# Filler products on TensorE, smaller first loads, the norms' floor as a max over pairs, two banks for the last output products, and new instruction lists

### What is the reference?

```python
def attn(x, wq, bq, wk, bk, wv, bv, wo, bo):         # one head of 64, causal
    q, k, v = x @ wq + bq, x @ wk + bk, x @ wv + bv
    w = softmax(q @ k.T / 8 + upper_triangle * -1e11)
    return (w @ v) @ wo + bo

def layer(x, wqkv, qs, ksc, wo, lg, lb, w1, b1, w2, b2):   # two of them
    h = shift_token(x)                               # second half of a row comes from the row before
    q, k, v = split(h @ wqkv)                        # 8 heads of 64
    q, k = rotary_xpos(l2norm(q) * qs, l2norm(k) * ksc)
    o = local_attention(q, k, v)                     # own and previous window of 128 tokens
    x = x + o @ wo
    h = layernorm(shift_token(x)) * lg + lb
    a, g = split(h @ w1 + b1)                        # 682 each
    return x + (a * gelu(g)) @ w2 + b2

x = layernorm(x + attn(x, ...))
x = layernorm(x + layer(layer(x, ...), ...))
# l2norm(t) = t / clip(norm(t), 1e-12)
```

### Which lines change?

- TensorE gets 14 calls of `stay_busy` with two 128x128 products of zeros each, whose result nobody reads: four ahead of the first transposes, two behind them, five ahead of the first scores, and three between later steps. They write the bank `py`.
- `bqk` is loaded with `wqk` in one transfer; `bvo`, `tab_scale` and `b2` come from DRAM already repeated for 128 partitions instead of being broadcast; of the causal mask only the last 128 columns are loaded (64 KB instead of 512 KB) and GpSimd zeroes the rest.
- The list of loads changes: `wqk` ahead of `wv`, `bvo` fourth after x's second part, x's third and fourth parts and `wo` ahead of the mask and the tables.
- `clip` takes the maximum of each sum of squares and its floor as a `tensor_reduce` over pairs, where one number of each pair is set once by GpSimd.
- The last two tiles' `narrow` become `narrow_last`: the two tiles interleaved in two banks, each chunk after its own wait.
- The lists of all five engines are reordered throughout.

```diff
         def load_wqk():
-            sp.dma_start(wqk_s[:], wqk).then_inc(w_in, 16)
-            sp.dma_start(bqk_s[:], bqk).then_inc(w_in, 16)
+            sp.dma_start(wqk_b[:], wqk).then_inc(w_in, 16)
...
         def load_bvo():
-            sp.dma_start(bvo_s[:], bvo.partition_broadcast(P)).then_inc(bvo_in, 16)
+            sp.dma_start(bvo_s[:], bvo).then_inc(bvo_in, 16)
         def load_cmask():
-            sp.dma_start(cm[:], cmask).then_inc(cm_in, 16)
+            sp.dma_start(cm[:, S - P:], cmask).then_inc(cm_in, 16)
...
             for layer, to in enumerate((tsc0, tsc1)):
-                sp.dma_start(to[:], tab_scale[layer].partition_broadcast(P)).then_inc(tab_in, 16)
+                sp.dma_start(to[:], tab_scale[:, layer]).then_inc(tab_in, 16)
...
-            for layer in range(DEPTH):
-                sp.dma_start(b2_s[:, layer], b2[layer].partition_broadcast(P)).then_inc(shared_in, 16)
+            sp.dma_start(b2_s[:], b2).then_inc(shared_in, 16)
...
     def on_gpsimd(pool):
+        pool.memset(zeros[:], 0.0).then_inc(s_zeros, 1)
...
+        def zero_cmask():
+            pool.memset(cm[:, 0:S - P], 0.0).then_inc(s_cm0, 1)
...
     def on_tensor(pe):
+        def stay_busy(n):
+            if n == 0:
+                pe.wait_ge(s_zeros, 1)
+            for _ in range(2):
+                pe.matmul(py[:, 0:P], zeros[:], zeros[:], start=True, stop=True)
...
+        pool.memset(ss[:], NORM_FLOOR).then_inc(pool_floor, 1)
...
-            dve.tensor_reduce(ss[:, n * H:(n + 1) * H], sq[:, n * H:(n + 1) * H], AX.X, ALU.add)\
+            dve.tensor_reduce(ss[:, n * H:(n + 1) * H, 0], sq[:, n * H:(n + 1) * H], AX.X, ALU.add)\
...
-            dve.tensor_scalar(rt[:, n * H:(n + 1) * H], ss[:, n * H:(n + 1) * H], NORM_FLOOR, None, ALU.max)\
+            dve.tensor_reduce(rt[:, n * H:(n + 1) * H], ss[:, n * H:(n + 1) * H], AX.X, ALU.max)\
...
-            dve.tensor_tensor(x_new_rows[:, e.window], p_mix[:, 0:E], x_new_rows[:, e.window], ALU.add).then_inc(dve_x, 1)
+            bank = p_val if e.g == TILES - 1 else p_mix
+            dve.tensor_tensor(x_new_rows[:, e.window], bank[:, 0:E], x_new_rows[:, e.window], ALU.add).then_inc(dve_x, 1)
...
+        def narrow_last(f):
+            tiles = ((p_mix, 0), (p_val, P))
+            for n in range(HF):
+                pe.wait_ge(dve_gT, f.done(HF + 1, n + 1))
+                for bank, c0 in tiles:
+                    three_pass(pe, bank[:, 0:E], (gT_h[:, n, c0:c0 + P], gT_l[:, n, c0:c0 + P]),
+                               (w2[0][:, n], w2[1][:, n]), n == 0, False)
+            pe.wait_ge(dve_gT, f.done(HF + 1, HF + 1))
+            for bank, c0 in tiles:
+                pe.matmul(bank[:, 0:E], gT_h[:, HF, c0:c0 + P], w2[0][:, HF], start=False, stop=False)
+                pe.matmul(bank[:, 0:E], gT_l[:, HF, c0:c0 + P], w2[0][:, HF], start=False, stop=True).then_inc(pe_w2, 1)
...
     a.load_x(1)
-    a.load_wv()
     a.load_wqk()
     t.load_weights("q", 0, 0)
+    a.load_wv()
+    a.load_bvo()
     t.load_weights("k", 0, 0)
+    a.load_x(3)
+    a.load_x(2)
+    a.load_wo()
     a.load_cmask()
     a.load_tables()
-    a.load_bvo()
-    a.load_wo()
+    t.first_row(T(0))
     t.load_weights("v", 0, 0)
...
+    a.stay_busy(0)
+    a.stay_busy(1)
+    a.stay_busy(2)
+    a.stay_busy(3)
     a.turn_x(0)
     a.turn_x(1)
+    a.stay_busy(4)
+    a.stay_busy(5)
     a.project_qk(0)
     a.project_v(0)
+    a.stay_busy(6)
+    a.stay_busy(7)
+    a.stay_busy(8)
+    a.stay_busy(9)
+    a.stay_busy(10)
     a.scores(0)
...
-    t.narrow(T(14))
-    pe.wait_ge(t_read.dve_x, 15)
-    t.narrow(T(15))
+    t.narrow_last(Q(7))
```

More of the change, by code:

```diff
@@ L454, in output @@
             pe.matmul(py[:, 0:E], zT[0:rows, j % 2], wo_s[0:rows], start=True, stop=True).then_inc(p_y, 1)
-        return calls(turn_x, project_qk, project_v, scores, turn_probs, values, output)
+        return calls(stay_busy, turn_x, project_qk, project_v, scores, turn_probs, values, output)
     read = namedtuple("Read", "xT_done qh_done ql_done kh_done kl_done v_done pT_done s_low zT_done y_done")(
@@ L1520, in order_on_gpsimd @@
-    t.inverse_norms(T(14), 1)
-    t.normalise(T(12), 1)
-    t.k_scaled(T(14))
-    t.inverse_std(T(10))
+    t.normalise(T(11), 0)
+    t.inverse_norms(T(12), 0)
+    t.inverse_std(T(9))
+    t.normalise(T(11), 1)
+    t.normalise_mixed(T(11))
+    t.q_sum(T(13))
+    t.weights_low("w1", 1, 0)
+    t.weights_low("w1", 1, 1)
+    t.normalise(T(12), 0)
+    t.inverse_norms(T(13), 0)
+    t.q_sum(T(14))
+    t.rope_table_again(7)
+    t.k_sum(T(14))
+    t.inverse_norms(T(14), 1)
+    t.inverse_std(T(10))
@@ L2102, in order_on_vector @@
-    t.k_sin(T(2), 0)
-    t.k_sin(T(2), 1)
+    t.q_sin(T(2), 0)
+    t.q_sin(T(2), 1)
+    t.x_low(T(3))
+    t.inverse_sums(T(0), 1)
+    t.q_cos(T(2))
     t.least_of(T(1), 0)
-    t.q_cos(T(2))
-    t.x_low(T(3))
     t.least_of(T(1), 1)
+    t.norms(T(2), 0)
     t.least_of(T(1), 2)
     t.least_of(T(1), 3)
-    t.norms(T(2), 0)
+    t.clip(T(2), 0)
     t.weights_low("wo", 0, 0)
+    t.x_low(T(4))
     t.least_of(T(1), 4)
+    t.inverse_sums(T(1), 0)
     t.least_of(T(1), 5)
-    t.clip(T(2), 0)
@@ L2115, in order_on_vector @@
-    t.q_sin(T(3), 0)
     t.least_of(T(1), 6)
     t.least_of(T(1), 7)
-    t.q_sin(T(3), 1)
-    t.inverse_sums(T(1), 0)
+    a.inverse_sum(5)
     t.k_cos(T(3))
+    t.norms(T(3), 1)
     t.k_sin(T(3), 0)
     t.k_sin(T(3), 1)
+    t.inverse_sums(T(1), 1)
+    t.clip(T(3), 1)
     t.k_low(T(2))
+    t.q_low(T(2))
     a.least(6)
-    t.inverse_sums(T(1), 1)
-    a.inverse_sum(5)
-    t.q_low(T(2))
-    t.norms(T(3), 1)
+    t.o_low(T(0))
+    t.q_sin(T(3), 0)
+    t.least_of(T(2), 0)
+    t.q_sin(T(3), 1)
@@ L2145, in order_on_vector @@
-    t.middle(T(0))
-    t.least_of(T(2), 6)
-    a.inverse_sum(6)
-    t.clip(T(3), 0)
+    t.least_of(T(2), 7)
+    t.clip(T(3), 0)
+    a.inverse_sum(6)
+    a.inverse_sum(7)
+    a.y_sum(5)
+    a.statistics(5)
+    t.k_low(T(3))
+    a.variance(5)
+    t.o_low(T(1))
+    t.inverse_sums(T(2), 1)
+    t.k_cos(T(4))
+    a.normed(5)
+    t.norms(T(4), 1)
+    t.middle(T(1))
     t.k_sin(T(4), 0)
     t.k_sin(T(4), 1)
-    t.least_of(T(2), 7)
-    t.k_low(T(3))
-    a.inverse_sum(7)
-    t.norms(T(4), 1)
@@ L2251, in order_on_vector @@
     t.normed(T(2))
-    t.norms(T(7), 1)
     t.middle(T(3))
@@ L2387, in order_on_vector @@
     t.gated_low(Q(2), 2)
+    t.norms(T(10), 0)
+    t.h_affine(Q(3))
     t.least_of(T(9), 4)
+    t.inverse_sums(T(9), 0)
+    t.gated(Q(2), 3)
     t.least_of(T(9), 5)
-    t.gated(Q(2), 3)
-    t.norms(T(10), 0)
     t.gated(Q(2), 4)
+    t.x_low(T(11))
+    t.least_of(T(9), 6)
+    t.gated_low(Q(2), 3)
+    t.gated(Q(2), 5)
+    t.q_low(T(10))
+    t.gated_low(Q(2), 4)
+    t.gated_low(Q(2), 5)
     t.clip(T(10), 0)
-    t.gated_low(Q(2), 3)
-    t.x_low(T(11))
-    t.inverse_sums(T(9), 0)
-    t.gated(Q(2), 5)
     t.k_low(T(10))
-    t.least_of(T(9), 6)
     t.least_of(T(9), 7)
-    t.h_low(Q(3))
-    t.q_low(T(10))
+    t.q_sin(T(11), 0)
+    t.norms(T(11), 1)
+    t.clip(T(11), 1)
     t.k_cos(T(11))
@@ L2546, in order_on_vector @@
     t.least_of(T(14), 3)
-    t.statistics(T(11))
-    t.q_cos(T(15))
+    t.o_low(T(12))
+    t.h_affine(Q(5))
+    t.norms(T(15), 1)
+    t.clip(T(15), 1)
     t.gated_low(Q(4), 2)
-    t.normed(T(11))
+    t.gated(Q(4), 3)
+    t.gated(Q(4), 4)
     t.norms(T(15), 0)
-    t.least_of(T(14), 4)
-    t.h_affine(Q(5))
-    t.gated(Q(4), 3)
-    t.o_low(T(12))
-    t.least_of(T(14), 5)
-    t.q_low(T(15))
-    t.least_of(T(14), 6)
+    t.middle(T(12))
+    t.gated_low(Q(4), 3)
+    t.gated_low(Q(4), 4)
     t.h_low(Q(5))
     t.inverse_sums(T(14), 0)
-    t.gated(Q(4), 4)
-    t.middle(T(12))
-    t.gated_low(Q(4), 3)
+    t.least_of(T(14), 4)
     t.gated(Q(4), 5)
+    t.least_of(T(14), 5)
+    t.least_of(T(14), 6)
     t.least_of(T(14), 7)
+    t.gated_low(Q(4), 5)
+    t.statistics(T(12))
+    t.clip(T(15), 0)
     t.k_low(T(15))
-    t.clip(T(15), 0)
-    t.gated_low(Q(4), 4)
+    t.q_low(T(15))
     t.inverse_sums(T(14), 1)
-    t.gated_low(Q(4), 5)
+    t.o_low(T(13))
+    t.x_new(T(8))
+    t.gated(Q(5), 0)
     t.least_of(T(15), 0)
@@ L2670, in order_on_tensor @@
     a.scores(1)
+    a.stay_busy(11)
     pe.wait_ge(a_read.s_low, 1)
     a.scores(2)
-    pe.wait_ge(a_read.s_low, 2)
-    a.scores(3)
     pe.wait_ge(a_read.ql_done, 1)
@@ L2677, in order_on_tensor @@
     a.turn_probs(0, 0)
-    a.turn_probs(1, 0)
+    pe.wait_ge(a_read.s_low, 2)
+    a.scores(3)
     pe.wait_ge(a_read.v_done, 1)
     a.values(0)
+    a.turn_probs(1, 0)
+    pe.wait_ge(a_read.s_low, 3)
+    a.turn_x(2)
     pe.wait_ge(a_read.pT_done, 1)
@@ L2710, in order_on_tensor @@
     t.project_v(T(0))
+    pe.wait_ge(t_read.dve_xT, 2)
+    a.output(3)
     pe.wait_ge(a_read.xT_done, 3)
@@ L2780, in order_on_tensor @@
     a.scores(6)
-    pe.wait_ge(a_read.zT_done, 5)
-    t.values(T(0), 0)
     t.values(T(0), 1)
@@ L2789, in order_on_tensor @@
```

(133 more changed lines are left out.)

1485 lines of the change are left out of this document (713 added, 772 removed).

### What does the profiler show before the change?

One profiled execution on the slowest core, in us unless ns is written; L12 is line 12 of the kernel. 1 busy time (PEld: TensorE's weight loads), 2 busy tenths in 40 slices (PEclk: granted clock), 3 DMA queues, 4 the chain that ended last, 5 costly groups with the idle time before them and its releaser, 6 DMA issues.

```text
span 369.9 us, 8281 instructions; the slowest of 8 cores (361.8 to 369.9 us)
## 1 busy us (share of the span) xinstructions
PE 335.7 (91%) x2724; PEld 290.0 (78%) x2724; DVE 289.3 (78%) x824; ACT 284.1 (77%) x666; POOL 269.0 (73%) x282
## 2 busy tenths in 40 slices
PE   2788899899999999999999999899799999999873
PEld 1556687688887988988898789788688799999772
DVE  0368999888899988878979977985597977866464
ACT  2456567997878998998889989895999999853350
POOL 0077879899999898889767878696798868723313
PEclk9859999999999999999999999999899999999998
DMA  6970106002021058100030010007111210000001
GB/s 165 272 220 3 28 3 184 2 2 66 10 82 41 2 149 218 29 0 8 3 94 2 0 31 3 7 7 215 35 57 33 64 25 15 11 21 24 16 14 57
DMA packets 13246, 20.50 MB, mean 55 GB/s; under 512 B 2466, under 2 KB 7956, under 8 KB 13076
## 3 DMA queue, kind: packets, MB, share of 16 engines
q1 hardware_dynamic: 13204, 19.98, 19.8%
HBM read 13.68 MB, written 1.05 MB: 40 GB/s over the span
## 4 chain that ended last, share of the span: by engine, by line
PE 44%; DVE 16%; ACT 15%; issue 9%; DMA 9%; SPq 3%; POOL 2%; DVEq 1%; ACTq 0%; POOLq 0%
PE p_pair L156 8%; PE p_pair L158 6%; PE p_pair L157 6%; ACT prob L862 4%; DMA w_as_it_came<-in_w_all 4%; PE p_values L1201 4%; DMA a_bvo<-in_bvo 3%; PE p_mixed L156 3%; PE p_mixed L157 3%; PE p_mixed L158 3%; DVE prob L1015 2%; PE p_values L445 2%; PE p_turn L1182 2%; DMA x_mid_and_shifted<-x_mid_and_shifted 1%; PE p_turn L1162 1%
## 5 line engine op out<-in xcount | busy, mean ns | idle before, releaser
L862 ACT ACTIVATE prob<-prob,least 128x256 f32<-128x256 f32 (+1 forms) x128 | 62.4, 490 | 2.7 <-DVE least L1015 2.2
L1015 DVE CUSTOM_DVE_ANT_0 prob<-p_pair,mask,inv_norm 128x256 f32<-128x256 f32 (+1 forms) x128 | 55.2, 457 | 7.4 <-PE p_turn L1182 5.9
L730 POOL TENSOR_TENSOR inv_norm<-norm_clipped,minus_half 128x8 f32<-128x8 f32 x32 | 53.2, 1661 | 10.5 <-DVE norm_clipped L991 9.9
L156 PE MATMUL p_pair<-hT_h,w_h 128*128 128x256 f32 (+1 forms) x176 | 51.8, 294 | 3.0 <-DVE hT_l L1071 1.6
L158 PE MATMUL p_pair<-hT_h,w_l 128*128 128x256 f32 (+1 forms) x176 | 49.7, 282 | 0.0
L157 PE MATMUL p_pair<-hT_l,w_h 128*128 128x256 f32 (+1 forms) x176 | 49.6, 282 | 0.0
L156 PE MATMUL p_pair<-wqkv_h,xT_h 128*128 128x512 f32 x96 | 41.2, 429 | 5.8 <-DVE gated L1080 1.7
L157 PE MATMUL p_pair<-wqkv_l,xT_h 128*128 128x512 f32 x96 | 37.9, 395 | 0.0
L158 PE MATMUL p_pair<-wqkv_h,xT_l 128*128 128x512 f32 x96 | 37.8, 393 | 0.0
L156 PEld LDWEIGHTS p_pair<-hT_h,w_h 128*128 128x128 f32 (+1 forms) x176 | 33.2, 189 | 4.2 <-issue 2.0
L157 PEld LDWEIGHTS p_pair<-hT_l,w_h 128*128 128x128 f32 (+1 forms) x176 | 33.3, 189 | 0.1
(11 more groups left out here) (161 smaller groups left out, 1167.0 us busy)
## 6 DMA issues: line engine op xcount, KB each, us to landing
v_prev_first<-v_own_first SPq DMA_DIRECT2D x32, 128.0 KB, 2.5
wqkv_as_it_came<-in_w_all SPq DMA_DIRECT2D x6, 512.0 KB, 8.3
w_as_it_came<-in_w_all SPq DMA_DIRECT2D x4, 704.0 KB, 6.9
w_as_it_came<-in_w_all SPq DMA_DIRECT2D x2, 640.0 KB, 3.9
x_rows<-in_x SPq DMA_DIRECT2D x4, 256.0 KB, 9.3
rope_tab<-in_tab_base SPq DMA_DIRECT2D x1, 1024.0 KB, 10.1
wo_as_it_came<-in_w_all SPq DMA_DIRECT2D x2, 512.0 KB, 8.4
rope_tab<-in_tab_base SPq DMA_DIRECT2D x2, 512.0 KB, 4.5
```

What stands on the lines that cost most here:

```text
L156: pe.matmul(out, lh, rh, start=start, stop=False)
L730: pool.tensor_tensor(r[:, t.slot(2), heads], rt[:, heads], half[:, heads], ALU.pow).then_inc(pool_r[n], 1)
L862: act.activation(prob[:, h, cols], prob[:, h, cols], ACT.Exp, bias=least[:, h:h + 1], scale=-1.0, accum_out=rsum[:, h:h + 1]).then_inc(act ...
L1015: dve.tensor_tensor_reduce(prob[:, h, cols], p_score[h % 2][:, c0 + cols.start:c0 + cols.stop], mask[:, a.slot(2), cols], r[:, a.slot(2), ...
```

### How fast was the old version?

| | before |
| --- | --- |
| time, median of 3 | 373.96 us (373.36 to 374.93) |
| the profiled execution's own time | 371.67 us |
| its span, slowest core (core 5) | 369.9 us |
| spans of the 8 cores | 361.8 to 369.9 us |
| PE busy | 335.7 us (91%), 2724 matmuls |
| DVE busy | 289.3 us (78%) |
| ACT busy | 284.1 us (77%) |
| POOL busy | 269.0 us (73%) |
| DMA | 20.50 MB, 13246 packets |

### What did the forecast say?

The slowest core sets the time, and the first stage decides how late core 5 ends. 374.0 - 6 - 2 - 3.5 = 362.5, put at 363.5 us with some lost in the dense middle, between 358.5 and 369.5.

### Did it help?

The kernel now needs 3.7% less time.

| | before | after |
| --- | --- | --- |
| time, median | 374.44 us | 360.61 us |
| ratio, 95% interval | | 0.963 (0.960 to 0.967) |
| the profiled execution's own time | 371.67 us | 360.81 us |
| its span, slowest core | 369.9 us (core 5) | 358.5 us (core 7) |
| spans of the 8 cores | 361.8 to 369.9 us | 353.8 to 358.5 us |

A forecast was written before the change was run, and what follows sets the result against it.

The forecast's parts named there:

- The fillers keep TensorE's clock up: TensorE's waits before the first transposes and first scores: fillers keep the clock at 2.4 GHz; 6 us counted.
- Earlier data: Start: bvo loads earlier, 448 KB of mask go, GpSimd's first sums need not follow the tables; 2 us counted.
- TensorE's clock in the start explains most of the 7.9 us between core 5 and the fast cores: First stage, 15 to 30 us: core 5's 1.2 GHz level explains most of its lag behind cores 0 and 3.
- Core 0 was not the floor of the start: First stage: with the clock kept at 2.4 GHz, core 5 should come near core 0; 6 of 7.9 us counted.
- The floor as a maximum over pairs: VectorE's floor of the norms: touches 32 instructions on an engine busy 78%; nothing counted.
- The two banks at the end: Last output products: chunks fall into TensorE's idle time, three tiles' layer norms still follow on VectorE; 3.5 us counted.
- The new order between 40 and 340 us: Middle, where TensorE is busy 95% or more: may bring or cost 2 us; 0 counted.

### Why was the prediction right in the sum and wrong in some of its terms?

**The outcome.** The kernel went from 374.44 to 360.61 us, and the forecast was 363.5 us. Four parts carry it. Taken out of the changed kernel one at a time, the two banks at the end cost 4.9 us, the fillers 3.9 us and the floor over pairs 2.5 us by the medians (5.9, 5.2 and 3.8 by the ratios); GpSimd's order at the start brought 2.3 us where it was put alone on top of the loads and fillers. The end is the largest of them; what the parts cost one at a time need not add up. By the traces the slowest core reaches the first product of the first layer 6.3 us earlier (33.54 to 27.21 us), the stretch behind the last gT_l, the last input of the output products, is 3.5 us shorter (11.2 to 7.7 us), and the middle is 1.6 us shorter. The largest share by stretch is the start, where fillers, earlier loads and GpSimd's new order act one behind the other.

**The fillers keep TensorE's clock up: 6 us forecast, 3.9 to 5.2 us measured.** The step was that products of zeros in TensorE's waits would hold it at 2.4 GHz from 15 to 30 us. It held: without them in the changed kernel the clock is 0.50 to 0.58 again from 15 to 25 us on core 5, and the kernel takes 364.5 us. But the gain belongs to the fillers together with the rest. Added alone to the kernel before, they kept the clock at 0.99 to 1.00 from 15 to 20 us on seven cores. Then the v rows waited for bvo until 18.8 to 25.3 us, the clock fell to between 0.50 and 0.76 at 20 to 25 us, and only 2.1 us by the ratio were won. The Trainium skill, "TensorE: Matmul & The Clock Gate", Part 1, says that the throttled clock is the default and that activity releases it; these traces agree, with 0.58 and 0.50 without the fillers and 1.00 with them.

**Earlier data: 2 us forecast, 1.1 us alone.** The loads alone gave 372.1 us against 373.1. With fillers they gave 3.0 us, about the sum.

**TensorE's clock in the start explains most of the 7.9 us between core 5 and the fast cores: this step failed.** Core 5 was only 2.8 us behind core 0 at the first layer product (33.54 against 30.72 us). Another 5.2 us opened later: 2.9 us of them at 245 to 262 us, where ScalarE stood waiting for the second layer's w1, 3.9 us on core 5 and 1.6 us on core 0, and about 1.4 us at 58 to 65 us, where it waited for the first layer's w1, 2.1 and 0.6 us. In a kernel with loads and fillers but the old lists, where all cores reach the layers at 29.7 to 31.1 us, the same two waits still part cores that end at 362.2 to 363.7 us from cores that end at 366.9 to 367.9 us. The same is seen over five kernels in which these loads kept their old place (the kernel before, alone and with the fillers, with the new loads, with both, and with both and GpSimd's order): of their 40 cores, the ten that waited at most 2.4 us in all took 319.6 to 321.4 us from the first layer product to the last gT_l, and the 13 that waited 5.4 us or more took 323.3 to 326.7 us. In the changed kernel the two waits are at most 1.0 us together. No run took them out alone, so their part is read from the traces.

**Core 0 was not the floor of the start: this step failed too.** The forecast let core 5 come near core 0, whose mean clock was higher. All cores came 3.2 to 4.9 us below its 30.7 us at the first layer product. For one thing, core 0 did not run at the full pace either: four products of 512 columns at 8 us took 3.78 us on it, as on the other cores, and 1.94 to 2.86 us in the changed kernel. For another, core 0 was bound by GpSimd's list, which did six rope tables and a memset of 0.89 us ahead of the first inverse deviation at 27.1 us, though its input was there at 24.3 us. With the loads, the fillers and only this order changed, the first layer product moved from 30.4 to 28.2 us in the mean, and the time from 369.4 to 367.1 us.

**The floor as a maximum over pairs: "nothing" forecast, 2.5 to 3.8 us measured. This term failed.** The argument was that VectorE is busy 78% and that 32 small instructions can't matter. With the old floor put back into the changed kernel it takes 363.1 us, 2.5 us more by the medians and 3.8 us by the ratios to the kernel before; the stretch from the first layer product to the last gT_l grows by 3.0 us in the mean. The trace of the kernel before shows what was overlooked, 387 ns in the mean for 8 values per partition:

```profile
L991 DVE TENSOR_SCALAR norm_clipped<-norms_sq 128x8 f32<-128x8 f32 x32 | 12.4, 387 | 0.1
```

The median is 172 ns, and the longest is 1,249 ns; the reduce takes 162 ns in the mean and never over 172. In the changed kernel VectorE's time in it is 9.5 us on the slowest core with the old floor and 4.9 us with the new one. The loss grows in steps along core 0: 0.8 us at 62, 1.4 at 122, 2.3 at 172 and 3.1 at 337 us. By which wait each stall reaches the end was not followed: GpSimd's idle time before its inverse norms, the instruction that reads this result, is about 12 us either way.

**The two banks at the end: 3.5 us forecast, 3.4 to 3.5 us measured** in the traces (11.1 to 11.2 us before, 7.6 to 7.8 us after, over the cores). With the old end put back the kernel takes 365.6 us, 4.9 us more, since on two cores the end then takes 12.9 and 13.5 us. On both TensorE falls to the 1.2 GHz level in it (0.50 at 350 to 355 us), on the slower one behind a wait of 2.9 us. The finer waits close that wait as well; the sum had not counted a fall of the clock there.

**The new order between 40 and 340 us: 0 forecast.** Net the middle moved from 322.1 to 321.7 us in the mean, though the floor alone is worth 3 us in the new lists. So the rest of the order there cost about 2.6 us in the mean, if the floor was worth as much in the old lists, which was not run, while it took away the late w1 that went with late cores. The metric is the slowest core, and the slowest gained 1.6 us in this stretch. With the w1 load alone moved forward in the old list the kernel lost 4.2 us, for the load then waited for its buffer until 239.2 us and held the row shifts behind it. The kernel before with all parts but only two places of the new lists took 365.0 us, 4.4 us more than the changed one. How the rest of this divides among the lists stays open.

The right total therefore owes something to luck: the fillers and loads brought less than the 8 us counted for them, and the floor and GpSimd's order made it up.

### What carries over to other kernels?

When cores of one program end at different times, lay marks along their traces and see where the difference opens, before one puts it down to the clock of the first stage. Look for instructions whose mean is far above their median: a small one that other engines wait for can cost microseconds also where its engine is busy only 78%. A filler pays less where a later wait lets the clock fall again: here it brought 2.1 us in the kernel with such a wait and 3.9 us in the changed one. And in a list with one queue a load can be moved forward only as far as its buffer is free.

### What did the runs show of the hardware?

The old floor's `tensor_scalar` ends, where it is slow, just behind an instruction of GpSimd. On core 5 of the kernel before, 12 of its 32 instances took over 0.25 us, and 11 of these end 0.03 or 0.04 us behind the end of a GpSimd `tensor_tensor`; on core 0 it is 12 of 13, at 0.02 to 0.04 us. Two of them, at 41 and 46 us on core 5 (ends at 42.43 and 42.40 us; 47.49 and 47.46 us):

```profile
41.33 1.07 POOL L745 TENSOR_TENSOR k_rot<-k_cos,inv_norm 128x512 f32<-128x512 f32 x1
41.42 1.01 DVE L991 TENSOR_SCALAR norm_clipped<-norms_sq 128x8 f32<-128x8 f32 x1
...
46.20 1.26 POOL L739 TENSOR_TENSOR k_cos<-k_cos,k_sin 128x512 f32<-128x512 f32 x1
...
46.82 0.67 DVE L991 TENSOR_SCALAR norm_clipped<-norms_sq 128x8 f32<-128x8 f32 x1
```

The reduce over 16 values took at most 172 ns in all 32 instances. That both engines compete for SBUF is the Trainium skill's, "GPSIMD Engine Reference", section Specifications: it has GpSimd share its SBUF interfaces with VectorE, with contention for VectorE's instructions in a mode of two ports or with two SBUF inputs. The trace agrees for this instruction, but no run told the modes apart.

The two cores of a pair (0 and 1, 2 and 3, 4 and 5, 6 and 7) seldom end together in the kernel before. Over 33 of its executions they end 5.2 us apart in the mean, and cores of different pairs 3.4 us; which of the two is late changes from one execution to the next. Over three executions of the changed kernel both are 1.3 us. In the profiled execution with loads and fillers but the old lists, the core of each pair that ends later is also the one with the longer waits for w1 (cores 0, 3, 5 and 7). That points at something that the two share in these transfers, but no run shows what.

The granted clock of the first stretches is not to be taken as TensorE's real pace. In the changed kernel without fillers, core 6 shows 1.00 from 0 to 35 us while a score product of 512 columns takes 0.78 us at 18.8 us, against 0.47 us with fillers. With them, on core 7, the first 16 filler matmuls took 3.79 us (0.24 us each) and 20 later ones 2.45 us (0.12 us each), though PEclk shows 1.00 for both stretches:

```profile
0.99 3.79 PE L399 MATMUL p_mixed<-a_zeros 128*128 128x128 f32 x16 [0.99 <-POOL a_zeros L258]
...
12.97 2.45 PE L399 MATMUL p_mixed<-a_zeros 128*128 128x128 f32 x20
```
